# Second attention: the row maximum taken two units ahead of the block transposition

### What is the reference?

```python
scale = DIM_HEAD ** (-0.5)                      # 64 ** -0.5
q = hidden_states @ Wq
k, v = jnp.split(hidden_states @ Wkv, 2, axis=-1)
q, k, v = (_heads_to_batch(t, 16) for t in (q, k, v))
scores = jnp.einsum('bid,bjd->bij', q, k) * scale
probs = jax.nn.softmax(scores, axis=2)
out = _batch_to_heads(jnp.einsum('bij,bjd->bid', probs, v), 16)
x = x + out @ Wo + bo
```

### What was edited?

VectorE takes one more maximum ahead of the loop, and in iteration u it takes the maximum of unit u+2 instead of u+1 before it transposes unit u. The number of score slots (three), of exponential buffers (two) and every other engine's program stay as they are.

```diff
             maximum(0)
+            maximum(1)
             for u in range(plan.END):
                 n, i = divmod(u, plan.PER_BLOCK)
-                if u + 1 < U:
-                    maximum(u + 1)
+                if u + 2 < U:
+                    maximum(u + 2)
                 if u < U:
                     turn(u)
```

### Where does the old version spend its time?

One profiled execution on the slowest core, in us unless ns is written; L12 is line 12 of the kernel. 1 busy time (PEld: TensorE's weight loads), 2 busy tenths in 40 slices (PEclk: granted clock), 3 DMA queues, 4 the chain that ended last, 5 costly groups with the idle time before them and its releaser, 6 DMA issues. The chain is left out here.

```text
span 1438.0 us, 20366 instructions
## 1 busy us (share of the span) xinstructions
PE 1281.2 (89%) x6408; PEld 776.6 (54%) x6408; DVE 1239.8 (86%) x2059; ACT 816.6 (57%) x1356; POOL 615.7 (43%) x733
## 2 busy tenths in 40 slices
PE   6999999987579999999999999999997589999998
PEld 3444444444444554554554545545543468888886
DVE  6878788843588999999999999999995779999998
ACT  2156666663455666665666666666552356666665
POOL 3312122111256776666776667676664001111110
PEclk9989999986689999999999999999998689999999
DMA  6701001000146676776677666667655067666662
GB/s 189 251 20 42 31 31 31 2 2 1 29 123 161 157 188 161 178 172 165 158 188 181 161 171 161 172 171 179 173 146 129 17 148 168 151 153 157 146 161 64
DMA packets 69802, 182.97 MB, mean 127 GB/s; under 512 B 17984, under 2 KB 27840, under 8 KB 65536
## 3 DMA queue, kind: packets, MB, share of 16 engines
q1 hardware_dynamic: 57264, 148.04, 40.9%
q0 software_dynamic: 12288, 33.57, 9.4%
q10 hardware_dynamic: 144, 0.07, 0.0%
HBM read 54.07 MB, written 9.96 MB: 45 GB/s over the span
## 5 line engine op out<-in xcount | busy, mean ns | idle before, releaser
L1054 ACT ACTIVATE a_probs<-a_scores,a_neg_max 128x1024 f32<-128x1024 f32 x256 | 285.4, 1115 | 187.8 <-DVE a_neg_max L954 185.1
L954 DVE TENSOR_REDUCE a_neg_max<-a_scores 128x1 f32<-128x1024 f32 x256 | 307.4, 1201 | 38.6 <-PE a_scores L880 37.6
L965 DVE STREAM_TRANSPOSE a_turned<-a_probs 128x1024 f32<-128x1024 f32 x256 | 314.9, 1230 | 2.7 <-ACT a_probs L1054 1.7
L1100 POOL COPY a_probsT<-a_turned 32x1024 f32<-32x1024 f32 x256 | 265.4, 1037 | 13.6
L893 PE MATMUL a_out_ps<-a_probsT,a_v 128*64 128x512 f32 x1024 | 244.4, 609 | 9.0 <-DMA a_probsT<-a_turned 8.8
L879 PE MATMUL a_scores<-a_k_hi,a_q 128*128 128x512 f32 x512 | 219.3, 428 | 22.2 <-ACT a_probs L1054 18.3
L579 ACT ACTIVATE a_probsT<-a_slots 128x1024 f32<-128x1024 f32 (+1 forms) x192 | 153.4, 811 | 113.6 <-PE a_slots L401 112.1
L880 PE MATMUL a_scores<-a_k_lo,a_q 128*128 128x512 f32 x512 | 204.3, 399 | 0.0
L1098 POOL DMA_DIRECT2D a_probsT<-a_turned x256 | 125.9, 498 | 133.7 <-issue 93.2
L1404 POOL TENSOR_TENSOR moe_w_lo<-moe_w,moe_w_hi 128x384 fp32r<-128x384 f32 x33 | 42.7, 1295 | 269.2 <-ACT moe_w_hi L1370 269.2
L879 PEld LDWEIGHTS a_scores<-a_k_hi,a_q 128*128 128x128 f32 x512 | 98.4, 192 | 91.0 <-issue 42.1
(11 more groups left out here) (194 smaller groups left out, 2283.2 us busy)
## 6 DMA issues: line engine op xcount, KB each, us to landing
a_probsT<-a_turned SPq DMA_DIRECT2D x512, 128.0 KB, 3.5
a_probsT<-a_turned POOLq DMA_DIRECT2D x256, 128.0 KB, 3.4
moe_comb<-comb_dram SPq DMA_DIRECT2D x64, 512.0 KB, 6.3
a_k_hi<-a_k_hi SPq DMA_DIRECT2D x64, 128.0 KB, 2.7
a_k_lo<-a_k_lo SPq DMA_DIRECT2D x64, 128.0 KB, 2.7
moe_w<-moe_w_dram SPq DMA_DIRECT2D x33, 192.0 KB, 4.8
a_q<-stacks_dram SPq DMA_DIRECT2D x32, 128.0 KB, 2.6
a_k<-stacks_dram SPq DMA_DIRECT2D x8, 512.0 KB, 4.3
```

The source lines that it names most:

```text
L954: nc.vector.tensor_reduce(neg_max[:, i:i + 1], scores[:, u % plan.SLOTS, :], axis=AX.X, op=ALU.max, negate=True).then_inc(max_ready, 1)
L965: nc.vector.transpose(turned[:, m % plan.TURNED, :, :, t, :], probs[:, u % plan.PROBS, :].rearrange("p (k c i) -> p c k i", c=4, i=32)).th ...
L1054: nc.scalar.activation(probs[:, u % plan.PROBS, :], scores[:, u % plan.SLOTS, :], ACT.Exp, bias=neg_max[:, j:j + 1], accum_out=sums[:, n % ...
L1100: nc.gpsimd.tensor_copy(in_place(m, a, a), as_turned(m, a, a)).then_inc(band_kept, 1)
```

### How fast was the old version?

| what | before |
|---|---|
| time, median of 3 runs (lowest to highest) | 1430.49 us (1428.87 to 1434.59) |
| profiled execution, its own time | 1439.78 us |
| span of the profile | 1438.0 us |
| TensorE busy | 1281.2 us (89%) |
| VectorE busy | 1239.8 us (86%) |
| ScalarE busy | 816.6 us (57%) |
| GpSimd busy | 615.7 us (43%) |

### Faster or slower?

The kernel now needs 4.0% more time.

| | before | after |
|---|---|---|
| time, median of 4 runs (lowest to highest) | 1429.68 us (1423.70 to 1434.59) | 1489.63 us (1487.41 to 1491.71) |
| ratio to before, 95% interval | | 1.0397 (1.0364 to 1.0430) |
| span of the profiled execution | 1438.0 us | 1485.7 us |
| first to last maximum of the second attention | 398.8 to 1092.2 us | 389.5 to 1140.2 us |

The kernel became slower by 4.0%. The stretch from the first to the last maximum grew from 693.4 to 750.7 us, by 57.3 us. (The two spans differ by less, 47.7 us, because in this execution everything ahead of the second attention ended 9.3 us earlier; no code differs there.)

A forecast was written before the change was run, and what follows sets the result against it. The prediction took VectorE to bound the second attention, waiting for scores behind TensorE's value-product bursts. Added waits of 3.3 us a step, about 51 us over some 15.5 steps, with nothing removed, gave 1480 us, range 1460 to 1493 us.

The forecast's parts named there:

- VectorE is the engine that sets the pace: Second attention: VectorE hardly rests; transpositions and maxima take 621 us, side work fills most of the rest, regular idle 30 us.
- ScalarE's 185 us of waiting for the maximum: Second attention: the change largely removes this 185 us wait, but it is idle time of an engine that isn't the limit.
- TensorE falls behind in a burst: Value-product bursts: a three-tile unit needs TensorE about 4 us, VectorE about 2.3 us; TensorE falls some 3.5 us behind per burst.
- the waits in a step grow from 1.65 to about 4.95 us: VectorE's waits for scores: second burst 1.65 to about 3.95 us, first burst now about 1.0 us; 3.3 us a step more.
- The sum: Added VectorE waits in both bursts: 3.3 us a step, about 51 us for some 15.5 steps; nothing on VectorE's path removed.
- The burst begins only when VectorE has freed the shared bank: Start of TensorE's burst of value products: bound to VectorE freeing the bank, so TensorE can't start it sooner.
- The strongest way to the other side: Earlier exponentials free score slots, VectorE's 29 us of waits vanish, about 1401 us; faster by over 0.5% had chance 0.04.

### Why the kernel became slower, and where the prediction was right and wrong

The main cause: VectorE waits for scores that TensorE makes behind its value products, which it makes in two bursts (eight key tiles each) per step of 16 units. In the profile the idle time of VectorE ahead of the maximum grew from 37.6 to 92.1 us, 54.5 of the 57.3 us by which the second attention grew. TensorE's program is unchanged, and inside the second burst its scores start at the same distances from the burst's beginning, 0.81, 4.56 and 8.82 us, as before (to 0.01 us); only VectorE stands at its maximum one transposition and one maximum earlier. In a step its waits rise from 1.65 to 4.71 us. No score slot is behind them: at each of the 73 waits from the second step on, the slot had been free for 2.2 us or more when TensorE began the scores. When six of eight key tiles of the value products were left out, all waits at TensorE's full granted clock went (75.0 us to none). That kernel still took 1431.87 us, 33 us more than the old order with the same cut (1398.57 us): with less work TensorE stood still more often, its granted clock fell to 0.50, and 35 us of waits stood there in place of the others.

The Trainium skill ("TensorE: Matmul & The Clock Gate", section "Step-by-step: what each phase is for") says that matmuls stay in program order and only weight loads are pulled ahead. The trace agrees: the scores at 713.51 us start only behind the 12 products begun at 710.78 us, 2.7 us later, although their score slot had been free since the exponentials begun at 708.41 us, which took 1.12 us.

Point by point:

- *VectorE is the engine that sets the pace, and ScalarE's 185 us of waiting for the maximum is idle time that costs nothing.* Right. That wait fell to 5.5 us with the change, a wait for the transposition took its place, and no time came back. With a third buffer for the exponentials ScalarE's idle time fell by 102 us, and no time came back either (1494.42 us, VectorE's waits 91.9 us).
- *TensorE falls behind in a burst, the change asks for its scores a unit earlier, and the waits in a step grow from 1.65 to about 4.95 us.* The mechanism was right and the size nearly so: 4.71 us. In the second burst the sum was 3.95 us and the measured one 1.30 + 1.87 + 0.61 = 3.78 us; in the first, 1.0 and 0.93 us. Over 16 steps the growth of 3.06 us makes 49 us; 46.5 us were found at full clock, against 51 us in the prediction.
- *The sum holds the waits in the bursts, about 51 us, and no other term.* Here a term was missing, 8.0 us of waits at a lower clock. After the second burst TensorE now has to wait for VectorE's division, for 2.1 us, and behind most of these idle times the granted clock falls to 0.50, so that scores outside the bursts come late too: each of the 12 waits at the lower clock (0.2 to 0.9 us) is shorter than the time that TensorE had just lost to the clock (0.9 to 1.7 us). Together with the waits in the bursts this makes 54.5 us, and the measured time lies 9.6 us above the predicted 1480 us, within the stated 1460 to 1493 us. When useless matmuls filled those idle times, the waits fell by 7.2 us and the granted clock from 450 to 1050 us went from 0.98 back to 1.00; the median (1487.93 against 1489.63 us) is too close to show it in the time.
- *The burst begins only when VectorE has freed the shared bank, so that TensorE can't start it sooner.* Only half of the story. (Into this bank TensorE makes a projection right ahead of the second burst.) The traces show the wait for the bank, 0.76 us ahead of the projection at 708.95 us. But with that projection moved behind the burst, TensorE waited for the transposed blocks from the DMA queues instead, and began its products only 0.5 us earlier; the kernel took 1509.87 us, since the projection's own work, and a wait of the next projection for the same bank, then delayed the scores at the end of the burst. Two conditions limit the start: the blocks arrive only half a microsecond ahead of the moment at which the bank lets the products begin, and the row of the kernel before (0.78 us, ended by VectorE's addition to x) names only the bank.
- *The strongest way to the other side, that earlier exponentials let TensorE be ahead when a burst begins.* It did not happen. ScalarE's exponentials do run earlier (in the median they end 3.3 us ahead of their transposition, against 1.1 us before), but TensorE's waits for a free slot were only 18.3 us in all and fell to 10.3 us. TensorE's start in the second burst is bound by the bank and by the transposed blocks, both of which hang on VectorE's own progress.

### What carries over to other kernels?

Here, taking a result earlier in VectorE's program gained nothing, since its producer couldn't make it earlier, and gave away the slack that had hidden the producer's bursts. Before moving such an instruction, count along the producer's longest burst when each result is ready and when the consumer would ask for it, before and after the move: here this gave the sum of the waits in each burst to within 0.2 us from durations of the old trace. And when one engine starts to wait, look at what the other engines then wait for: here waits of TensorE lowered its granted clock and brought 8.0 us of new waits outside the bursts.

### What was not expected of the hardware?

The granted clock fell behind short idle times of TensorE, and not behind every one. In the changed kernel TensorE stood still for 2.1 us or longer ahead of the output projection 16 times from the second step on, and within 2.5 us of 11 of these the clock went from 1.00 to 0.50 (2.4 to 1.2 GHz). The length of one idle time didn't decide it: with six of eight value tiles left out, none of 25 idle times of 1.5 to 2.0 us was followed so by a fall, and with nine of a step's 16 tiles left out and some idle times filled with useless matmuls, 12 of 31 of 1.0 to 1.5 us were. With six of eight tiles left out the mean granted clock from 450 to 1050 us was 0.88. At 0.50 successive matmuls of 512 columns in the scores start 0.43 us apart (661.15, 661.57, 662.00 us in the kernel with six of eight tiles left out), at 1.00 0.23 us (713.85, 714.08, 714.31 us in the changed kernel). The Trainium skill ("TensorE: Matmul & The Clock Gate", section "Wait — 56ns, not 53.3ns?") gives 426.7 and 215.7 ns for these two; the first agrees, the second is a little under the 0.23 us that this kernel shows. Leaving work out of an engine is therefore no clean experiment here: the cut of the value products, meant to remove one cause of lateness, brought 35 us of waits of another (44.0 us less the 9 us of the start), and only sorting the waits by the granted clock told the two apart.
